# Five of eight key blocks transposed by transfers, and queries laid out in DRAM by half tiles: graph attention and graph convolution

## The chip, the core and the metric

The kernel runs on one core of a Trainium2 chip. The core has five engines with programs of their own: TensorE (PE in the profile; its weight loads are PEld) multiplies matrices and transposes, VectorE (DVE) and ScalarE (ACT) work on rows and can read the accumulators in PSUM, GpSimd (POOL) works on SBUF only, and SyncE (SP) issues transfers, which 16 DMA engines carry out. Engines wait for each other by semaphores. The metric is the device time of the kernel in microseconds, lower is better.

## The reference

x is 4096 nodes of 256 features, adj a 4096 x 4096 matrix of zeros and ones, both fp32. Layer 0 is attention with 8 heads of 64 features, masked by adj; layer 1 is a mean over neighbours. Each is followed by a residual sum and a layer norm.

```python
adj0 = jnp.maximum(adj, eye)
q, k, v = (einsum('nd,hdk->hnk', x, W) for W in (Wqs, Wks, Wvs))
scores = einsum('hqk,hmk->hqm', q, k) * kd ** -0.5 + 0.01 * eye - 1e16 * (1 - adj0)
x = layernorm(x + einsum('hqm,hmk,hko->qo', softmax(scores), v, Wo))
h_neigh = (adj / (adj.sum(axis=1, keepdims=True) + 1e-5)) @ x
x = layernorm(x + relu(h_neigh @ W_neigh.T + b_neigh + x @ W_self.T + b_self))
```

## The kernel before, in words

**Two halves of a number.** Most products are made in fp16 with each fp32 number split into a high half and a low half (the rest, low = x - high). Keys stand in kstack with high rows in partitions 0 to 63 and low rows in 64 to 127; queries are loaded twice, into both partition halves, as q_hi and q_lo.

**Setup, to 190 us.** TensorE transposes all of x (L527), then projects queries and keys (L542; four pairs of heads, eight blocks of 512 nodes each) and values (L551). ScalarE takes the high half out of PSUM (L776), VectorE the low half (L946, L949), into one of two staging buffers (stage). Each pair of heads is then written from there: query planes to DRAM (q_planes, L280, two transfers a pair), key planes into kstack (L301, four a pair). A buffer is taken again when its transfers have landed (pair_out).

**Attention, 190 to about 2525 us.** A tile is 128 query nodes, 32 tiles in all; the inner step is a head, called g in the code, 256 in all. The scores of a head are 128 x 4096, in four chunks of 1024, which are eight key blocks of 512. For each chunk TensorE makes scores (L567), VectorE adds the mask and takes a maximum (L982), ScalarE exponentiates (L791). For the product with the values the probabilities must stand transposed. Before, blocks 0 to 3 (chunks 0 and 1) are transposed by TensorE in fp32 (L587, four 128x128 a block); ScalarE copies each block's high half from PSUM to probT (L803) and VectorE subtracts the low half (L994). Chunks 2 and 3 are split first (the high plane by ScalarE, L798, or by GpSimd, L476; the low plane by GpSimd, L482) and transposed by SyncE's DMA_TRANSPOSE into crossT, four transfers of 256 KB a head (L321, L325). The value products are L598 (from probT) and L607 (from crossT). ScalarE's row_low (L809) and VectorE's L1009 finish the head. The functions named slot give each engine's order inside a head: TensorE works on head g and on the scores of g + 2.

**Once a tile.** GpSimd builds the next tile's mask (L444 to L467) from four adjacency pieces of 512 KB (L267), the attention output is transposed (L616) and projected (L624), y_tile is loaded and stored, and the next queries come in eight transfers of 64 KB (L288).

**Layer 1, to the end.** Adjacency is transposed on TensorE and multiplied (L723, L734). The change does not touch it.

The order is written out by hand; each engine's loop over tiles runs the same body with counts in registers. What sets it around the change: exp_ready in the order of chunks 3, 0, 2, 1; av_done, six a head, which frees crossT for SyncE; crossed, which frees the planes.

## Time and profile before

| | us |
|---|---|
| median of 3 runs | 2885.42 (2883.81 to 2886.10) |
| the profiled execution | 2883.65 |
| its span | 2881.9 |
| TensorE busy | 2846.1 (99%) |
| VectorE busy | 2260.5 (78%) |
| ScalarE busy | 2285.3 (79%) |
| GpSimd busy | 1561.1 (54%) |
| SyncE's DMA queue | 73.3% of 16 engines' time |

The profiled execution's time is 1.8 us more than its span. Busy is a union of intervals; a matmul's interval overlaps its neighbour's, so the cost of one in a row is better read from the distance of starts or from the chain of waits than from its mean duration. The granted TensorE clock is 0.999 of full speed over the whole span.

### The profile page before, as it was taken

The numbers are of one execution on the slowest core, as the hardware profiler recorded it, in microseconds if no ns is written. First come the engines' busy times: TensorE is split into PE (matmuls) and PEld (weight loads), VectorE is DVE, ScalarE is ACT, GpSimd is POOL, SyncE is SP. The second block draws the span as 40 slices with busy tenths as digits, with TensorE's granted clock in tenths as the row PEclk, the third lists the DMA queues.
The fourth block names the chain that finished last, engine by engine and source line by source line (L and its number), as shares of the span: only waits on it lengthen the run. The fifth ranks groups of instructions, "written<-read, shape, count | busy, mean of one in ns | idle before, by whom it ended". The sixth has DMA issues, their size and how long they took to land.

```text
span 2881.9 us, 82413 instructions
## 1 busy us (share of the span) xinstructions
PE 2846.1 (99%) x27656; PEld 2092.6 (73%) x27656; DVE 2260.5 (78%) x4807; ACT 2285.3 (79%) x3970; POOL 1561.1 (54%) x1094
## 2 busy tenths in 40 slices
PE   8999999999999999999999999999999999999999
PEld 4447777777777777777777777777777777745555
DVE  2358888888888888888888888888888888845555
ACT  3258888888888888888888888888888888846564
POOL 0016666666666666666666666666666666500000
PEclk9999999999999999999999999999999999999999
DMA  6628877777777777777777777777777777755674
GB/s 199 153 51 152 153 157 156 158 154 157 156 156 157 157 156 155 157 156 157 155 157 155 156 156 157 156 156 155 155 156 156 157 156 158 125 188 201 263 258 153
DMA packets 1210881, 462.95 MB, mean 161 GB/s; under 512 B 1162448, under 2 KB 1188304, under 8 KB 1204688
## 3 DMA queue, kind: packets, MB, share of 16 engines
q1 hardware_dynamic: 1210832, 462.33, 73.3%
q8 instruction: 27, 0.44, 0.1%
q14 instruction: 22, 0.18, 0.0%
HBM read 168.56 MB, written 16.78 MB: 64 GB/s over the span
## 4 chain that ended last, share of the span: by engine, by line
PE 93%; SPq 2%; DMA 2%; ACT 1%; POOL 1%; issue 1%; DVE 0%; POOLq 0%; DVEq 0%; ACTq 0%
PE banks L567 29%; PE banks L598 15%; PE banks L607 15%; PE banks L587 14%; PE banks L734 8%; PE banks L542 4%; PE banks L723 2%; PE banks L702 2%; PE banks L624 2%; PE banks L551 1%; SPq L325 1%; DMA flank<-in_adj_dram 1%; SPq L321 1%; POOL prob L482 1%; PE banks L616 0%
## 5 line engine op out<-in xcount | busy, mean ns | idle before, releaser
L982 DVE CUSTOM_DVE_ANT_0 prob<-banks,addmask 128x1024 f32<-128x1024 f32 x1024 | 1245.1, 1218 | 277.7 <-PE banks L567 171.4
L791 ACT ACTIVATE prob<-prob,neg_max 128x1024 f32<-128x1024 f32 x1024 | 1168.5, 1153 | 12.0 <-DVE neg_max L989 12.0
L482 POOL TENSOR_TENSOR prob<-prob,flank 128x1024 f16<-128x1024 f32 x512 | 1095.9, 2140 | 127.1 <-ACT flank L798 89.8
L994 DVE TENSOR_TENSOR probT<-banks,probT 128x512 f16<-128x512 f32 x1024 | 675.5, 681 | 31.5 <-ACT probT L803 31.4
L476 POOL CAST flank<-prob 128x1024 f16<-128x1024 f32 x256 | 265.4, 1037 | 750.6 <-ACT prob L791 747.2
L567 PE MATMUL banks<-kstack,q_hi 128*128 128x512 f16 x2048 | 609.3, 379 | 4.7 <-DVE chunk_max L982 2.7
L567 PE MATMUL banks<-kstack,q_lo 128*128 128x512 f16 x2048 | 609.2, 379 | 0.0
L598 PEld LDWEIGHTS banks<-vstack,probT 128*128 128x128 f16 x8192 | 509.7, 98 | 126.0 <-issue 10.8
L598 PE MATMUL banks<-vstack,probT 128*128 128x128 f16 x8192 | 582.7, 219 | 2.3 <-DVE probT L994 1.9
L803 ACT ACTIVATE probT<-banks 128x512 f16<-128x512 f32 x1024 | 555.2, 597 | 33.4 <-PE banks L587 1.0
L607 PE MATMUL banks<-vstack,crossT 128*128 128x128 f16 x8192 | 541.0, 219 | 4.5 <-DMA crossT<-prob 4.4
L607 PEld LDWEIGHTS banks<-vstack,crossT 128*128 128x128 f16 x8192 | 500.0, 98 | 58.6 <-DMA crossT<-prob 6.1
L587 PE MATMUL banks<-ident,prob 128*128 128x128 f32 x4096 | 533.9, 273 | 1.5 <-ACT prob L791 1.5
L587 PEld LDWEIGHTS banks<-ident,prob 128*128 128x128 f32 x4096 | 438.6, 140 | 1.9 <-ACT prob L791 1.7
L567 PEld LDWEIGHTS banks<-kstack,q_lo 128*128 128x128 f16 x2048 | 200.4, 98 | 241.6
L798 ACT ACTIVATE flank<-prob 128x1024 f16<-128x1024 f32 x256 | 271.6, 1061 | 2.0 <-DMA crossT<-prob 1.9
L809 ACT ACTIVATE row_low<-banks,inv_sum 128x64 f32<-128x64 f32 x256 | 80.4, 314 | 243.0 <-PE banks L598 243.0
L734 PE MATMUL banks<-vstack 128*128 128x512 f16 x1024 | 241.2, 379 | 0.0
L567 PEld LDWEIGHTS banks<-kstack,q_hi 128*128 128x128 f16 x2048 | 177.5, 98 | 74.3 <-DVE chunk_max L982 12.4
L791 ACT ACTIVATION_READ_ACCUMULATOR prob<-prob,neg_max 128x1 f32 x1024 | 208.9, 204 | 0.0
L734 PEld LDWEIGHTS banks<-vstack 128*128 128x128 f16 x1024 | 95.0, 98 | 91.6
L462 POOL TENSOR_SCALAR addmask<-flank 128x1024 f32<-128x1024 f32 x128 | 133.0, 1046 | 33.7 <-DMA flank<-in_adj_dram 23.5
(83 smaller groups left out, 1618.1 us busy)
## 6 DMA issues: line engine op xcount, KB each, us to landing
flank<-in_adj_dram SPq DMA_DIRECT2D x128, 512.0 KB, 4.3
addmask<-in_adj_dram SPq DMA_DIRECT2D x16, 2048.0 KB, 7.7
flank<-in_adj_dram SPq DMA_DIRECT2D x16, 2048.0 KB, 9.3
q_planes<-vstack SPq DMA_DIRECT2D x8, 1024.0 KB, 5.8
q_hi<-q_planes SPq DMA_DIRECT2D x128, 64.0 KB, 2.4
q_lo<-q_planes SPq DMA_DIRECT2D x128, 64.0 KB, 2.3
kstack<-vstack SPq DMA_DIRECT2D x16, 512.0 KB, 8.1
crossT<-flank SPq DMA_TRANSPOSE x512, 3.3
```

The lines of the kernel that those rows point to most:

```text
L476: pool.tensor_copy(high_plane[:, 1, :], prob[:, h % 2, 3 * CHUNK:N]).then_inc(plane_high_ready[1], 1)
L482: pool.tensor_tensor(low_plane(h, i), prob[:, h % 2, first:first + CHUNK], high_plane[:, i, :], ALU.subtract).then_inc(plane_low_ready[i], 1)
L567: mm = pe.matmul(score_ps[c % 2][:, b, :], q[:, h, :], kstack[:, h, c * CHUNK + b * SUB:c * CHUNK + (b + 1) * SUB], start=(part == 0), sto ...
L587: mm = pe.transpose(bank_of(s)[:, b * P:(b + 1) * P], prob[:, h % 2, m * P:(m + 1) * P], ident[:, :])
L598: mm = pe.matmul(av_ps, probT[:, s % NPT, b, part, :], vstack[:, h, s * BS + b, :], start=(s == 0 and b == 0 and part == 0), stop=(s == 2 ...
L607: mm = pe.matmul(av_ps, crossT[:, i, part, b, :], vstack[:, h, CROSS[i] * CB + b, :], start=False, stop=False)
L734: mm = pe.matmul(banks[:, 4 + i, :], adjT[i][:, m * P:(m + 1) * P], gsplit[:, m].rearrange("p s d -> p (s d)"), start=(m == 0), stop=(m == ...
L791: act.activation(cols, cols, ACT.Exp, bias=neg_max[:, h % 2:h % 2 + 1], accum_out=chunk_sum[:, h % 2, c:c + 1]).then_inc(exp_ready, 1)
L798: act.activation(high_plane[:, 0, :], prob[:, h % 2, 2 * CHUNK:3 * CHUNK], ACT.Copy).then_inc(plane_high_ready[0], 1)
L803: act.activation(probT[:, s % NPT, :, 0, :], bank_of(s).rearrange("p (b q) -> p b q", b=BS), ACT.Copy).then_inc(hi_ready, 1)
L982: dve.tensor_tensor_reduce(prob[:, h % 2, cols], score_ps[c % 2].rearrange("p b n -> p (b n)"), addmask[:, cols], 1.0, LOWEST, ALU.add, AL ...
L994: dve.tensor_tensor(probT[:, s % NPT, :, 1, :], bank_of(s).rearrange("p (b q) -> p b q", b=BS), probT[:, s % NPT, :, 0, :], ALU.subtract). ...
```

## The change

1. TensorE transposes blocks 0, 2 and 3 (TURNED). Block 1 (HALF) is split in SBUF: ScalarE writes its high plane (plane_half), GpSimd its low plane (half_low), both into the last 512 columns of the head's own prob row, and one more DMA_TRANSPOSE of 256 KB brings both planes into the new tile halfT (cross_half). Its products are half_values. The three banks and three probT buffers now belong to one block each.
2. The order inside a head changes on all engines: ScalarE exponentiates all four chunks of the next head in one slot, in the order 3, 2, 0, 1; the last product of a head no longer slips into the next slot; VectorE takes the maximum in the slot of the last chunk. GpSimd builds mask chunks in the order 0, 2, 1, 3, the last two a head later.
3. Queries stand in DRAM as q_tiles, in the layout in which half a tile (four heads) is taken, so a load is one contiguous transfer of 256 KB, two a tile. The second partition half is made by two DRAM-to-DRAM copies during setup, for which SyncE waits (q_doubled). They are written by 64 transfers of pieces of 256 bytes.
4. Queries are projected for 1024 nodes and all heads at a time, between the transposes of x; the first projection needs half of x.

The diff, cut:

```diff
+    TURNED = (0, 2, 3)
+    NPE = len(TURNED)
     CROSS = (2, 3)
+    HALF = 1
     CB = CHUNK // P
-    NPT = 3
-    NAV = NPE + len(CROSS)
-
-    EXP_COUNT = {3: 1, 0: 2, 2: 3, 1: 4}
+    NAV = NPE + len(CROSS) + 1
+
+    EXP_COUNT = {3: 1, 2: 2, 0: 3, 1: 4}
+    MASK_COUNT = {0: 1, 2: 2, 1: 3, 3: 4}
...
+    q_tiles = nc.dram_tensor("q_tiles", [T, 2, 2 * KD, 2, HH, P], F16, kind="Internal").ap()
...
+        def half_planes(h):
+
+            return prob[:, h % 2, N - SUB:N].bitcast(F16).rearrange("p (s n) -> p s n", s=2)
...
+        OUT_COUNT = (0, 256, 512, 576, 640)
...
-                for s in range(2):
-                    sp.dma_start(q_planes[s, j * P:(j + 1) * P, :], stage[:, j % 2, s, :]
-                                 ).then_inc(pair_out[j % 2], 16)
+                tiles = slice(j * T // 4, (j + 1) * T // 4)
+                for h in range(H):
+                    for s in range(2):
+                        sp.dma_start(q_tiles[tiles, h // HH, 0:KD, s, h % HH, :].rearrange("t k n -> k t n"),
+                                     stage[(h % 2) * KD:(h % 2 + 1) * KD, j % 2, s,
+                                           (h // 2) * CHUNK:(h // 2 + 1) * CHUNK].rearrange(
+                                               "k (t n) -> k t n", n=P)).then_inc(pair_out[j % 2], 16)
             def load_q(t, part):
-
-                heads = slice(part * HH * KD, (part + 1) * HH * KD)
-                for s, q in enumerate((q_hi, q_lo)):
-                    for half in range(2):
-                        sp.dma_start(q[half * KD:(half + 1) * KD, part * HH:(part + 1) * HH, :],
-                                     q_planes[s, heads, bass.ds(t * P, P)].rearrange(
-                                         "(h k) n -> k h n", k=KD)).then_inc(q_loaded[part], 16)
+                sp.dma_start(q_sb[:, part].rearrange("p s h n -> p (s h n)"),
+                             q_tiles[t, part].rearrange("k s h n -> k (s h n)")).then_inc(q_loaded[part], 16)
             for i in range(2):
                 sp.wait_ge(pair_out[i], OUT_COUNT[2])
+            for part in range(2):
+                sp.dma_start(q_tiles[:, part, KD:2 * KD].rearrange("t k s h n -> t (k s h n)"),
+                             q_tiles[:, part, 0:KD].rearrange("t k s h n -> t (k s h n)")).then_inc(q_doubled, 16)
+            sp.wait_ge(q_doubled, 32)
...
+            def cross_half(g, h):
+                wait_apart(sp, half_low_ready, g + 1)
+                if later(g, 1):
+                    wait_apart(sp, av_done, g * NAV)
+                sp.dma_start_transpose(halfT[:, :, :, :].rearrange("p s b q -> p (s b) q"),
+                                       half_planes(h).rearrange("p s n -> p (s n)")).then_inc(half_crossed, 16)
...
             def slot(t, h):
                 g1, h1, _ = head(t, h, 1)
-                g2, _, _ = head(t, h, 2)
                 in_tiles = later(t, 0)
                 more = in_tiles and (not isinstance(t, int) or t + 1 < T)
                 if live(g1):
+                    cross_high(g1, 1)
                     cross_low(g1, h1, 1)
+                if h == 5 and more:
+                    next_piece(t + 1, 3)
+                if live(g1):
                     cross_high(g1, 0)
                     cross_low(g1, h1, 0)
-                if h == 5 and more:
-                    next_piece(t + 1, 3)
+                    cross_half(g1, h1)
...
+            def half_low(g, h):
+                wait_apart(pool, half_high_ready, g + 1)
+                planes = half_planes(h)
+                pool.tensor_tensor(planes[:, 1, :], prob[:, h % 2, HALF * SUB:(HALF + 1) * SUB], planes[:, 0, :],
+                                   ALU.subtract).then_inc(half_low_ready, 1)
...
+                if h == 6 and more:
+                    write_mask(t + 1, 1, diagonal)
+                if live(g1):
+                    plane_low(g1, h1, 1)
                 if h == 6 and more:
                     write_mask(t + 1, 3, diagonal)
                 if live(g1):
                     plane_low(g1, h1, 0)
+                    half_low(g1, h1)
                 if h == 5 and more:
-                    write_mask(t + 1, 1, diagonal)
                     write_mask(t + 1, 2, diagonal)
             slot(-1, H - 1)
...
+            def queries(i):
+                pe.wait_ge(xT_emptied, 4 * i + 4)
+                for k in range(8):
+                    n = 8 * i + k
+                    if n >= 4:
+                        pe.wait_ge(kv_lo, n - 3)
+                    project_x(wq, 4 + n % 4, k // 2, 2 * i + k % 2)
+
+            turn_x(0)
+            turn_x(1)
             pe.wait_ge(wq_loaded, 16 * DC)
-            n = 0
-            for w in (wq, wk):
-                if n > 0:
-                    pe.wait_ge(wkv_loaded, 16 * 2 * DC)
-                for j in range(PAIRS):
-                    for m in range(NS):
-                        if n >= 8:
-                            pe.wait_ge(kv_lo, n - 7)
-                        for c in range(DC):
-                            mm = pe.matmul(banks[:, n % 8, :],
-                                           w[:, c, 2 * j:2 * j + 2, :].rearrange("p h k -> p (h k)"),
-                                           xT_all[:, c, m * SUB:(m + 1) * SUB],
-                                           start=(c == 0), stop=(c == DC - 1))
-                        mm.then_inc(kv_filled, 1)
-                        n += 1
+            for i in range(4):
+                queries(i)
+                if i < 2:
+                    turn_x(i + 2)
...
+            def half_values(g, h):
+
+                pe.wait_ge(half_crossed, 16 * (g + 1))
...
                 if live(g):
                     turn(g, h, t, 0)
                     turn(g, h, t, 1)
-                    turn(g, h, t, 2)
                 if live(g2):
                     scores(g2, h2, t2, 0)
                     scores(g2, h2, t2, 1)
                 if live(g):
+                    turn(g, h, t, 2)
                     values(g, h, 0)
-                    turn(g, h, t, 3)
                     cross_values(g, h, 1)
+                if live(g2):
+                    scores(g2, h2, t2, 2)
                 if live(g):
                     values(g, h, 1)
-                if live(g2):
-                    scores(g2, h2, t2, 2)
+                    cross_values(g, h, 0)
                 if h == 0 and tile_before:
                     turn_att(t - 1)
                 if h == 1 and tile_before:
                     project(t - 1)
-                if live(g):
-                    cross_values(g, h, 0)
                 if live(g2):
                     scores(g2, h2, t2, 3)
                 if live(g):
-                    values(g, h, 3)
+                    values(g, h, 2)
+                    half_values(g, h)
...
+            def plane_half(g, h):
+
+                act.wait_ge(exp_ready, g * NC + EXP_COUNT[0])
+                act.wait_ge(plane_low_ready[1], g + 1)
+                act.activation(half_planes(h)[:, 0, :], prob[:, h % 2, HALF * SUB:(HALF + 1) * SUB], ACT.Copy
+                               ).then_inc(half_high_ready, 1)
...
+                if live(g1):
+                    exps(g1, h1, 3)
+                if live(g):
                     high(g, 1)
+                if live(g1):
+                    exps(g1, h1, 2)
+                if live(g):
                     high(g, 2)
                 if live(g1):
-                    exps(g1, h1, 3)
+                    plane_high(g1, h1)
                     exps(g1, h1, 0)
+                    exps(g1, h1, 1)
+                if h == 0 and later(t, 1):
+                    take_turned(t - 1)
+                if live(g1):
+                    plane_half(g1, h1)
...
-                if live(g1):
-                    max_of_row(g1, h1)
-                if live(gb):
-                    keep_head(gb, hb, tb)
                 if h == 2 and later(t, 1):
                     y_stats(t - 1)
                 if live(g):
@@ -1032,25 +1106,26 @@
                 if live(g2):
                     add_mask(g2, h2, t2, 0)
                 if live(g):
+                    invert_sum(g, h)
                     low(g, 1)
-                    low(g, 2)
-                    sum_row(g, h)
                 if live(g2):
                     add_mask(g2, h2, t2, 1)
                 if live(g):
-                    invert_sum(g, h)
+                    low(g, 2)
                 if h == 2 and later(t, 1):
                     y_aggr(t - 1)
                 if h == 3 and later(t, 1):
                     y_keep(t - 1)
-                if live(g):
-                    low(g, 3)
                 if live(g2):
                     add_mask(g2, h2, t2, 2)
+                    add_mask(g2, h2, t2, 3)
+                    max_of_row(g2, h2)
+                if live(g):
+                    keep_head(g, h, t)
                 if h == 1 and later(t, 1):
                     add_output(t - 1)
-                if live(g2):
-                    add_mask(g2, h2, t2, 3)
+                if live(g1):
+                    sum_row(g1, h1)
```

**TensorE, one head of the first tile.** Before (L587 transposes, L567 scores, L598 and L607 value products):

```order
L587 MATMUL banks<-ident,prob 128x128 x12
L567 MATMUL banks<-kstack,q_hi 128x512 x2
L567 MATMUL banks<-kstack,q_lo 128x512 x2
L567 MATMUL banks<-kstack,q_hi 128x512 x2
L567 MATMUL banks<-kstack,q_lo 128x512 x2
L598 MATMUL banks<-vstack,probT 128x128 x8
L587 MATMUL banks<-ident,prob 128x128 x4
L607 MATMUL banks<-vstack,crossT 128x128 x16
L598 MATMUL banks<-vstack,probT 128x128 x8
L567 MATMUL banks<-kstack,q_hi 128x512 x2
L567 MATMUL banks<-kstack,q_lo 128x512 x2
L607 MATMUL banks<-vstack,crossT 128x128 x16
```

In the kernel after (L637 transposes, L619 scores, L648 and L665 value products, L657 those of block 1):

```order
L637 MATMUL banks<-ident,prob 128x128 x8
L619 MATMUL banks<-kstack,q_sb 128x512 x8
L637 MATMUL banks<-ident,prob 128x128 x4
L648 MATMUL banks<-vstack,probT 128x128 x8
L665 MATMUL banks<-vstack,crossT 128x128 x16
L619 MATMUL banks<-kstack,q_sb 128x512 x4
L648 MATMUL banks<-vstack,probT 128x128 x8
L665 MATMUL banks<-vstack,crossT 128x128 x16
L619 MATMUL banks<-kstack,q_sb 128x512 x4
L648 MATMUL banks<-vstack,probT 128x128 x8
L657 MATMUL banks<-vstack,halfT 128x128 x8
```

The twelve transposes at the head of the slot are eight, the third block's four come behind two chunks of scores, and none follow; eight products from halfT close the head.

**SyncE in the setup**, from the query planes to the key planes, before:

```order
L267 DMA flank<-in_adj_dram 128x1024 x4
L280 DMA q_planes<-vstack 128x4096 x8
L288 DMA q_hi<-q_planes 64x4x128 x2
L288 DMA q_lo<-q_planes 64x4x128 x2
L288 DMA q_hi<-q_planes 64x4x128 x2
L288 DMA q_lo<-q_planes 64x4x128 x2
L301 DMA kstack<-vstack 64x4096 x16
```

And after, where L299 writes the queries, L311 copies them within DRAM and L305 loads them:

```order
L284 DMA flank<-in_adj_dram 128x1024 x4
L299 DMA q_tiles<-vstack 64x8x128 x64
L311 DMA q_tiles<-q_tiles 32x2x32768 x2
L305 DMA q_sb<-q_tiles 128x1024 x2
L321 DMA kstack<-vstack 64x4096 x16
```

Eight large writes are 64 small ones, and the copies with their wait now stand ahead of the key planes (kstack).

**ScalarE, one head of the first tile.** Before (L791 exponentials, L803 copies out of PSUM, L798 the high plane of chunk 2):

```order
L809 ACTIVATE row_low<-banks,inv_sum 128x64
L803 ACTIVATE probT<-banks 128x4x128 x3
L791 ACTIVATE prob,chunk_sum<-prob,neg_max 128x1024 x3
L803 ACTIVATE probT<-banks 128x4x128
L798 ACTIVATE flank<-prob 128x1024
L791 ACTIVATE prob,chunk_sum<-prob,neg_max 128x1024
```

After (L855, L874 and L862 are the same three, L869 is plane_half, L880 row_low):

```order
L880 ACTIVATE row_low<-banks,inv_sum 128x64
L874 ACTIVATE probT<-banks 128x4x128
L855 ACTIVATE prob,chunk_sum<-prob,neg_max 128x1024
L874 ACTIVATE probT<-banks 128x4x128
L855 ACTIVATE prob,chunk_sum<-prob,neg_max 128x1024
L874 ACTIVATE probT<-banks 128x4x128
L862 ACTIVATE flank<-prob 128x1024
L855 ACTIVATE prob,chunk_sum<-prob,neg_max 128x1024 x2
L869 ACTIVATE prob<-prob 128x512
```

One of four copies is gone; the others stand between exponentials of the next head, and plane_half closes the slot.

## Rows read from the trace of the kernel before

**Rows 1.** Stretches: us, busy of PE, PEld, DVE, ACT, POOL, clock, DMA, GB/s.

```profile
1437.00:1509.70 72.70, 72.70 (x785) 57.24 (x783) 62.85 (x133) 63.44 (x115) 48.78 (x34) 1.00 0.79 157
400.00:2400.00 2000.00, 1999.39 (x21489) 1568.23 (x21487) 1727.71 (x3636) 1742.26 (x3114) 1345.64 (x937) 1.00 0.78 157
1418.10:1426.90 8.80, 8.80 (x98) 6.89 (x97) 7.01 (x16) 7.83 (x15) 7.09 (x7) 1.00 1.01 193
1462.10:1470.90 8.80, 8.80 (x100) 6.89 (x98) 7.79 (x17) 7.84 (x15) 5.33 (x4) 1.00 0.66 130
```

**Rows 2.** Chain of waits, one head in the tile loop: start us, us, what.

```profile
1409.29 1.31 PE banks L587 x12
1410.61 1.73 PE banks L567 x8
1412.33 0.45 PE banks L598 x8
1412.78 0.44 PE banks L587 x4
...
1418.08 1.32 PE banks L587 x12
```

**Rows 3.** Timeline of TensorE, output projection of two neighbouring tiles: start us, us, instruction.

```profile
1451.22 1.89 PE L624 MATMUL banks<-wreg 128*128 128x256 f32 x8
...
1523.66 1.89 PE L624 MATMUL banks<-wreg 128*128 128x256 f32 x8
```

**Rows 4.** Timeline of ScalarE within one head.

```profile
1418.11 0.31 ACT L809 ACTIVATE row_low<-banks,inv_sum 128x64 f32<-128x64 f32 x1 [0.83 <-PE banks L598]
1418.56 1.57 ACT L803 ACTIVATE probT<-banks 128x512 f16<-128x512 f32 x3
1420.00 1.16 ACT L791 ACTIVATE prob<-prob,neg_max 128x1024 f32<-128x1024 f32 x1
...
1423.88 1.06 ACT L798 ACTIVATE flank<-prob 128x1024 f16<-128x1024 f32 x1
1424.82 1.15 ACT L791 ACTIVATE prob<-prob,neg_max 128x1024 f32<-128x1024 f32 x1
```

**Rows 5.** The page, costliest groups: busy us, mean ns of one, idle before.

```profile
L982 DVE CUSTOM_DVE_ANT_0 prob<-banks,addmask 128x1024 f32<-128x1024 f32 x1024 | 1245.1, 1218 | 277.7 <-PE banks L567 171.4
L482 POOL TENSOR_TENSOR prob<-prob,flank 128x1024 f16<-128x1024 f32 x512 | 1095.9, 2140 | 127.1 <-ACT flank L798 89.8
L994 DVE TENSOR_TENSOR probT<-banks,probT 128x512 f16<-128x512 f32 x1024 | 675.5, 681 | 31.5 <-ACT probT L803 31.4
```

**Rows 6.** Tile crossT, all its transfers: us from issue to landing.

```profile
DMA to landing us min/median/max: 3.0/3.2/5.4
```

**Rows 7.** Timeline of SyncE's issues in the loop: start us, us, what.

```profile
1412.36 1.40 SPq L288 DMA_DIRECT2D q_hi<-q_planes  x2
...
1418.41 1.23 SPq L321 DMA_TRANSPOSE crossT<-flank  x1
1419.73 1.28 SPq L325 DMA_TRANSPOSE crossT<-prob  x1
...
1440.04 0.35 SPq L267 DMA_DIRECT2D flank<-in_adj_dram  x1
...
1442.85 2.05 SPq L325 DMA_TRANSPOSE crossT<-prob  x1
```

**Rows 8.** Timeline of TensorE at the start: last transposes of x, query projections.

```profile
15.78 6.06 PE L527 MATMUL banks<-ident,vstack 128*128 128x128 f32 x40 [1.11 <-DMA vstack<-in_x_dram]
22.84 55.20 PE L542 MATMUL banks<-prob,probT 128*128 128x512 f32 x128 [1.01 <-ACT prob L768]
```

**Rows 9.** Transfers at 36 to 80 us: GB/s in 40 equal slices.

```profile
GB/s 0 0 119 432 402 417 417 119 0 0 0 0 0 0 0 357 380 447 402 320 0 0 0 0 0 0 0 119 469 365 462 372 119 0 0 0 0 0 0 0
```

**Rows 10.** Timeline of SyncE at the start: a weight load of 1024 pieces.

```profile
16.58 1.10 SPq L260 DMA_DIRECT2D wreg<-in_L_gnn_Wks_dram  x1
```

**Rows 11.** The page, DMA issues: count, KB each, median us to landing.

```profile
kstack<-vstack SPq DMA_DIRECT2D x16, 512.0 KB, 8.1
```

More of the change, by code:

```diff
@@ L251, in _, with load_x @@
         def _(sp):
-            for i in range(4):
+            def load_x(i):
                 sp.dma_start(x_all[:, i * T // 4:(i + 1) * T // 4, :],
@@ L258, in _ @@
                              ).then_inc(wq_loaded, 16)
+            for i in range(1, 4):
+                load_x(i)
             for c in range(DC):
@@ new lines, in turn_x @@
+            def turn_x(i):
+                pe.wait_ge(x_loaded[i], 16)
+                for n in range(4):
+                    if i > 0:
+                        pe.wait_ge(xT_emptied, (i - 1) * 4 + n + 1)
+                    for b in range(BS):
+                        t = i * QT + (n % 2) * BS + b
+                        mm = pe.transpose(banks[:, n, b * P:(b + 1) * P],
+                                          x_all[:, t, (n // 2) * P:(n // 2 + 1) * P], ident[:, :])
+                    mm.then_inc(xT_filled, 1)
@@ new lines, in project_x @@
+            def project_x(w, n, j, m):
+                for c in range(DC):
+                    mm = pe.matmul(banks[:, n, :], w[:, c, 2 * j:2 * j + 2, :].rearrange("p h k -> p (h k)"),
+                                   xT_all[:, c, m * SUB:(m + 1) * SUB], start=(c == 0), stop=(c == DC - 1))
+                mm.then_inc(kv_filled, 1)
+            def queries(i):
[5 more added lines that the diff above has]
+                    project_x(wq, 4 + n % 4, k // 2, 2 * i + k % 2)
@@ L601, in values @@
+            def half_values(g, h):
+                pe.wait_ge(half_crossed, 16 * (g + 1))
+                for b in range(BS):
+                    for part in range(2):
+                        mm = pe.matmul(av_ps, halfT[:, part, b, :], vstack[:, h, HALF * BS + b, :],
+                                       start=False, stop=(b == BS - 1 and part == 1))
                 mm.then_inc(av_done, 1)
@@ L628, in slot @@
             def slot(t, h):
-                gb, hb, _ = head(t, h, -1)
                 g, _, _ = head(t, h, 0)
```

177 lines of the change are left out of this document (87 added, 90 removed).

## The prediction

> **What bounds the kernel now.** I read the busy shares first, then the chain of waits, then the stretches and the queues. Over 2000 us of the tile loop TensorE is busy 1999.39 us and no other engine more than 1742 [rows 1]. The reader should see in the chain that one head is a closed row of TensorE pieces [rows 2]: it begins at 1409.29 and the next at 1418.08, so a head takes 8.79 us. A tile of 8 heads is the distance of two output projections, 1523.66 - 1451.22 = 72.44 us [rows 3]. So a microsecond of TensorE work that leaves a head shortens the kernel by one, as long as nobody else becomes late. That second half is the real question, because VectorE (62.85 us), ScalarE (63.44) and the DMA engines (0.79, or 57.2 us) are each busy over 57 of a tile's 72.4 us [rows 1].
>
> **The loop, TensorE.** Twelve transposes take 1.31 us and four take 0.44 [rows 2], so one is 0.1097 us. Before there are 16 a head, after 12. The value products stay 64 a head (one block's eight now read halfT). Gain: 256 heads x 4 x 0.1097 = 112.3 us; a head becomes 8.35 us and a tile 72.44 - 3.51 = 68.93.
>
> **The loop, ScalarE.** It loses one copy out of PSUM (128x512) and gets plane_half, a 128x512 conversion inside SBUF. Three PSUM copies start 1.44 us before the next piece, 0.48 each; the 128x1024 conversion holds the engine 0.94 us until the next exponential [rows 4]. Plane_half has no row: between 0.47 (half of 0.94) and 0.94, I take 0.5, since its width is half. Sum of a head: 4 x 1.16 + 3 x 0.48 + 0.94 + 0.31 + 0.5 = 7.83 us, under 8.35. It is nothing beside TensorE, with 0.5 us to spare.
>
> **The loop, VectorE and GpSimd.** VectorE loses one subtraction of 0.68 us a head [rows 5], so its tile falls to 62.85 - 5.4 = 57.4 us. GpSimd gets half_low, 128x512, where the 128x1024 subtraction takes 2.14 [rows 5]; between 0.5 and 2.14, taken as 1.07. Its tile goes from 48.8 to 57.4 us of 68.9.
>
> **The loop, who is late.** I walk a head from TensorE's first transpose (0 us) by these durations. Scores of the head two on are finished at 1.75, 2.6, 5.25 and 7.45, the last product at 8.35. ScalarE: row_low from 0.05, first copy to 1.0, chunk 3 of the next head exponentiated by 2.2, chunk 2 by 3.8, high plane by 5.3, chunks 0 and 1 by 6.4 and 7.6, plane_half by 8.1. TensorE wants chunk 0 at 8.35 and chunk 1 at 8.8: 1.2 us or more in hand. VectorE's last masked chunk is done at 8.7 and its maximum is wanted at 9.35. GpSimd ends half_low at about 9.2. SyncE is held before the first transfer until 4.4 (the product that frees crossT) and then issues five transfers 1.3 us apart to 10.8; queued behind a waiting one are the others and the adjacency pieces. With a landing after 3.2 [rows 6] halfT is full at about 12.8 and wanted at 16.2; the cross transfers land 2.6 us or more ahead. In heads 4 to 6 GpSimd also builds the next mask, and the mask of chunk 1 now comes a head later, so VectorE is about 1.2 us late once a tile; that fits under the 1.3 to 1.6 us in hand. I put 3 us for it over the whole loop (bounds 0 and 30, 1 us a tile).
>
> **The loop, DMA.** A head without other traffic shows a share of 0.66 over 8.8 us for four transposing transfers, 1.45 us each [rows 1]. Eight more a tile add 11.6 us to 57.2: 68.8 of 68.93, full on paper. Against that, neighbours were issued 1.32 us apart [rows 7] and half of all landed within 3.2 us of issue, the worst in 5.4 [rows 6], so the engines passed one each 1.3 us without a growing queue. Forty at 1.32 make 52.8, four adjacency pieces perhaps 2 each: 61, under 68.9. The query loads go from eight issues a tile (two took 1.40 [rows 7]) to two of the plain kind (0.35 [rows 7]); their bytes stay. I take the engines as just sufficient, at no cost. The Trainium skill, DMA: Bandwidth & Descriptors, section Latency and other measured facts, gives a transposing DMA 261 GB/s in the non-contiguous case; by it one of 256 KB would be an estimated 1.0 us and the engines far from full. No row here goes that fast, so the rows decide.
>
> **The setup.** Four edits on one path. (a) Queries begin after half of x instead of all. The last forty transposes took 6.06 us, 0.15 each, and the projection ran from 22.84 for 55.20 to 78.04 [rows 8]. It may now begin at about 15; with 32 transposes in between (4.8) it ends at 75: -3 us. A pair of heads' worth (1024 nodes) then comes every 16.2 us. (b) Each of these is written by 16 DMAs of 512 pieces instead of two. 256 pieces cost 0.70 us of issue [rows 7], 1024 pieces 1.10 [rows 10]; 512 lie between, I take 0.85, or 13.6 us per 16, inside 16.2. (At 1.33 they would not fit.) The last set goes out from 76.4 to 90 and has landed at 92. (c) Then two DRAM-to-DRAM copies read and write 8.4 MB, and SyncE waits for them. No row shows such a copy. Below, the 1 MB planes at 417 GB/s [rows 9]: 20 us. Above, the loop's small pieces, 157 GB/s at a share of 0.79 [rows 1], so 199 when full: 42. I take 28, nearer the fast row since its pieces are large too: done at 122. (d) Only then can SyncE send the key planes (8.1 us to landing [rows 11]), which free ScalarE's staging buffer at about 131 for the third key pair. TensorE projects two key pairs by 75 + 27.6 = 102.6 (13.8 a pair, a quarter of 55.20) and fills eight banks by 116.4. It then stands until about 132: +16. Setup together: +13, from -3 (the copy hidden) to +47 (copy 42, issue 1.33).
>
> The Trainium skill, the same page and section, says that copies whose rows lie 512 KiB apart in HBM ran at 207 GB/s. The copied halves lie exactly 512 KB apart from tile to tile. By that rule the copies would take an estimated 41 us, the setup +26 and the kernel 2801 us. No run here shows it.
>
> **The sum.** 2883.65 - 112.3 + 13 + 3 = 2787 us for the profiled execution; the median of the runs is 1.8 us higher, so 2789.
>
> **The rivals.** One: the handovers ScalarE, GpSimd, SyncE, DMA come late in the heads with masks and pieces, about 1.5 to 2 us a tile. For it: a transfer behind an adjacency piece took 2.05 us to issue [rows 7], and one landed after 5.4 [rows 6]. Against it: 2.6 us and more in hand. At 1.8 us for 32 tiles, +58: 2845. Two, the other side: the DMA engines become the bound. The work is 68.8 us a tile; it decides from a reachable share of 68.8 / 72.44 = 0.95 on. At 0.94 a tile takes 73.2, +0.75 over before for 32 tiles, +24, and with the setup 2922. For it: the sum above, and the adjacency head already at 1.01 [rows 1]. Against it: that same 1.01 was reached, at 193 GB/s against 130. Three: the DRAM copy is quick or hidden, the setup costs nothing, TensorE alone decides: 2774. Four, that the change doesn't do what it says: transposes might be hidden beside weight loads, so that removing them gives less. But they stand one after another in the chain at 0.11 each [rows 2], so I give it no chance of its own.
>
> **How the numbers follow.** The forecast of 2789 has 0.66, rival one 0.16, rival two 0.10, rival three 0.08. The range runs from 2772, the setup hidden, to 2850, which takes in a slow copy (+14, 2803, or 2823 with slow issue) and rival one; outside are rival two and the far end of one, together under 2 in 10. The likeliest case alone spans 2774 to 2823. A change of 0.2% is 5.8 us, about what a measurement can tell. Faster holds the forecast, one and three less a little for a worse one: 0.89; within 0.2% 0.01; slower 0.10.
>
> **What would show it.** Right: tile distance 68.9 to 69.1 us, TensorE still busy over 99% of the loop, transposes 3072 instead of 4096 there, no transfer landing later than about 6 us, plane_half at 0.5 and half_low at 1.1, and one gap of TensorE in the key projections of 5 to 45 us, released by the key planes. Wrong: a tile over 70 with TensorE waiting for crossT, halfT or an exponential; a DMA share near 1 with landing times that grow; gaps in the query projections behind the 64 writes; or no gap at all in the keys.

## The result: slower, 3155.68 us against 2885.59

The changed kernel takes 3155.68 us (four runs between 3152.88 and 3174.6). Before took 2885.59 (2883.81 to 2886.1). The ratio is 1.0951, with an interval of 1.0919 to 1.0983. The prediction was 2789, with a range up to 2850: the sign is wrong. The profiled execution has a span of 3155.1 us.

From the page of the changed kernel: the span, the busy times, one of the DMA queues, the chain that ended last.

```profile
span 3155.1 us, 84187 instructions
...
PE 2869.7 (91%) x26632; PEld 2043.8 (65%) x26632; DVE 2112.0 (67%) x4551; ACT 2290.8 (73%) x3970; POOL 1845.4 (58%) x1350
...
q8 instruction: 287, 4.70, 0.6%
...
PE 56%; SPq 16%; issue 11%; DMA 9%; POOL 5%; ACT 2%; DVE 0%; POOLq 0%; ACTq 0%; DVEq 0%
```

The same queue and the chain on the page of the kernel before:

```profile
q8 instruction: 27, 0.44, 0.1%
...
PE 93%; SPq 2%; DMA 2%; ACT 1%; POOL 1%; issue 1%; DVE 0%; POOLq 0%; DVEq 0%; ACTq 0%
```

Two lines point at the cause. The chain now has 11% "issue", time in which an engine waited for nothing that the profile shows; TensorE was 93% of the chain before and is 56%. This line alone would not do: the last version below has 9% "issue" in its chain and not this fault. The other line is the surer one. q8, one of the two queues that bring the engines instructions (the other, q14, moved 24 packets and 22 before), moved 287 packets where it moved 27. Its share of 0.6% looks like nothing, which is why it is easily passed over. 4.70 MB in 287 packets is 16 KB a packet.

Stretches of the changed kernel, with the columns of [rows 1]: 2000 us of the loop, one tile, and a short piece at the beginning of a tile's first head.

```profile
400.00:2400.00 2000.00, 1809.21 (x18429) 1366.92 (x18427) 1432.22 (x3055) 1564.31 (x2785) 1422.51 (x1040) 0.94 0.97 167
1530.90:1612.39 81.49, 72.86 (x752) 55.08 (x749) 58.18 (x125) 63.36 (x114) 57.65 (x43) 0.96 0.96 168
1512.00:1518.70 6.70, 4.65 (x16) 2.48 (x17) 2.64 (x6) 2.99 (x7) 3.16 (x2) 0.50 0.95 166
```

Where [rows 1] had TensorE busy for 1999.39 of 2000 us, it is now busy for 1809.21, and at a lower clock. Its timeline over the first head of a tile and the end of that tile and the next (start us, us, instruction, idle time before it and its releaser) shows where:

```profile
1510.80 1.09 PE L637 MATMUL banks<-ident,prob 128*128 128x128 f32 x8 [2.98 <-issue]
1514.05 3.60 PE L619 MATMUL banks<-kstack,q_sb 128*128 128x512 f16 x8 [2.15 <-issue]
...
1530.90 1.95 PE L682 MATMUL banks<-wreg 128*128 128x256 f32 x8
1534.43 1.04 PE L637 MATMUL banks<-ident,prob 128*128 128x128 f32 x8
1542.78 1.04 PE L637 MATMUL banks<-ident,prob 128*128 128x128 f32 x8
...
1577.40 1.07 PE L665 MATMUL banks<-vstack,crossT 128*128 128x128 f16 x16 [2.40 <-DMA crossT<-prob]
...
1612.39 1.95 PE L682 MATMUL banks<-wreg 128*128 128x256 f32 x8
```

The output projections (L682) answer to [rows 3]: 1612.39 - 1530.90 = 81.5 us a tile, not 72.44 and not 68.9. The two heads shown in the quiet part of the tile begin 8.35 us apart (1542.78 - 1534.43), exactly what the prediction's arithmetic gave. Between 1530.90 and 1612.39 the loss sits in two places. The first is a tile's first head (the rows show it for the tile before): two idle times of 2.98 and 2.15 us that end by "issue", and then eight score products that take 3.60 us instead of the usual 1.89, at a granted clock of 0.50, the lower of the two levels, 1.2 GHz; it falls within the second idle time and stays low to 1518.7. The second is the heads behind the adjacency pieces, where the products from crossT stand for 2.40 us. All waits of TensorE of these kinds, over the whole run (total us, times, longest):

```profile
PE banks L637 <- issue: 88.5, 29, 3.7
PE banks L665 <- DMA crossT<-prob: 84.8, 59, 4.1
PE banks L619 <- issue: 60.3, 29, 2.7
```

The two that end by "issue" come twenty-nine times each: once for each jump back to the start of TensorE's tile loop. The DMA view of the one tile from 1530.90 to 1612.39 has this line in it; the same view of a tile before (1451.22 to 1523.66) has no line of this queue at all:

```profile
q8 instruction: 9, 0.15, 0.8%
```

Nine packets a tile, and 29 x 9 + 27 = 288, against 287 on the page.

### The profile page after: what moved, and what is told of

It is laid out like the page before. It is cut to its first block, busy times and chain, and to the rows that moved or that the text cites. A ratio compares the mean times of both kernels' runs of the same rounds, so it can differ in the third digit from the quotient of the medians.

```text
span 3155.1 us, 84187 instructions
## 1 busy us (share of the span) xinstructions
PE 2869.7 (91%) x26632; PEld 2043.8 (65%) x26632; DVE 2112.0 (67%) x4551; ACT 2290.8 (73%) x3970; POOL 1845.4 (58%) x1350
## 4 chain that ended last, share of the span: by engine, by line
PE 56%; SPq 16%; issue 11%; DMA 9%; POOL 5%; ACT 2%; DVE 0%; POOLq 0%; ACTq 0%; DVEq 0%
PE banks L619 17%; PE banks L665 8%; DMA crossT<-prob 7%; PE banks L788 7%; PE banks L637 7%; PE banks L648 6%; SPq L341 5%; SPq L345 5%; POOL prob L511 3%; PE banks L574 2%; SPq L351 2%; PE banks L657 2%; PE banks L777 2%; PE banks L682 2%; ACT prob L855 2%
## 5 line engine op out<-in xcount | busy, mean ns | idle before, releaser
L855 ACT ACTIVATE prob<-prob,neg_max 128x1024 f32<-128x1024 f32 x1024 | 1166.0, 1141 | 7.2 <-DVE neg_max L1069 7.2
L619 PE MATMUL banks<-kstack,q_sb 128*128 128x512 f16 x4096 | 1072.4, 397 | 63.3 <-issue 60.3
L619 PEld LDWEIGHTS banks<-kstack,q_sb 128*128 128x128 f16 x4096 | 392.1, 101 | 417.8 <-issue 126.4
L665 PE MATMUL banks<-vstack,crossT 128*128 128x128 f16 x8192 | 554.3, 222 | 85.0 <-DMA crossT<-prob 84.8
L874 ACT ACTIVATE probT<-banks 128x512 f16<-128x512 f32 x768 | 451.7, 588 | 226.6 <-PE banks L637 208.2
L1074 DVE TENSOR_TENSOR probT<-banks,probT 128x512 f16<-128x512 f32 x768 | 523.9, 682 | 112.3 <-ACT probT L874 103.5
L665 PEld LDWEIGHTS banks<-vstack,crossT 128*128 128x128 f16 x8192 | 488.0, 99 | 96.2 <-DMA crossT<-prob 95.6
L637 PE MATMUL banks<-ident,prob 128*128 128x128 f32 x3072 | 451.8, 283 | 95.1 <-issue 88.5
L648 PEld LDWEIGHTS banks<-vstack,probT 128*128 128x128 f16 x6144 | 419.4, 100 | 131.4 <-issue 8.8
L648 PE MATMUL banks<-vstack,probT 128*128 128x128 f16 x6144 | 480.3, 222 | 1.8 <-DVE probT L1074 1.8
L637 PEld LDWEIGHTS banks<-ident,prob 128*128 128x128 f32 x3072 | 362.1, 145 | 169.5 <-issue 106.3
L862 ACT ACTIVATE flank<-prob 128x1024 f16<-128x1024 f32 x256 | 270.4, 1056 | 187.8 <-DMA crossT<-prob 186.5
L517 POOL TENSOR_TENSOR prob<-prob 128x512 f16<-128x512 f32 x256 | 296.7, 1159 | 137.1 <-ACT prob L869 136.6
L855 ACT ACTIVATION_READ_ACCUMULATOR prob<-prob,neg_max 128x1 f32 x1024 | 197.0, 192 | 0.0
L880 ACT ACTIVATE row_low<-banks,inv_sum 128x64 f32<-128x64 f32 x256 | 78.6, 307 | 120.6 <-PE banks L657 118.9
L869 ACT ACTIVATE prob<-prob 128x512 f16<-128x512 f32 x256 | 158.3, 618 | 0.0
L657 PE MATMUL banks<-vstack,halfT 128*128 128x128 f16 x2048 | 158.1, 221 | 0.0
```

What stands on the lines that cost most here:

```text
L517: pool.tensor_tensor(planes[:, 1, :], prob[:, h % 2, HALF * SUB:(HALF + 1) * SUB], planes[:, 0, :], ALU.subtract).then_inc(half_low_ready, 1)
L619: mm = pe.matmul(score_ps[c % 2][:, b, :], q_sb[:, h // HH, part, h % HH, :], kstack[:, h, c * CHUNK + b * SUB:c * CHUNK + (b + 1) * SUB], ...
L637: mm = pe.transpose(bank_of(k)[:, b * P:(b + 1) * P], prob[:, h % 2, m * P:(m + 1) * P], ident[:, :])
L648: mm = pe.matmul(av_ps, probT[:, k, b, part, :], vstack[:, h, TURNED[k] * BS + b, :], start=(k == 0 and b == 0 and part == 0), stop=False)
L665: mm = pe.matmul(av_ps, crossT[:, i, part, b, :], vstack[:, h, CROSS[i] * CB + b, :], start=False, stop=False)
L855: act.activation(cols, cols, ACT.Exp, bias=neg_max[:, h % 2:h % 2 + 1], accum_out=chunk_sum[:, h % 2, c:c + 1]).then_inc(exp_ready, 1)
```

## What was asked of the chip

```
         begins   ends   length   in packets of 256 (16 KB of 64 bytes)
before    2506    4138    1632    6.4
after     2478    4083    1605    6.3
```

A body of 6.3 or 6.4 packets touches seven or eight of them, depending on where it begins. After is shorter, but begins 28 instructions earlier. If theory one holds, moving the code by the right few instructions must cure it, and moving it by one whole packet must not.

**Moving after's code by 64.** A wait that is met at once, written 128 times ahead of TensorE's first one; the built program has 64 instructions more for it:

```
+            for _n in range(128):
+                pe.wait_ge(const_ready, 1)
```

> The kernel after, with 64 more instructions (waits that are already met) ahead of TensorE's program, so that its tile loop stands 64 instructions later in the code. Theory A: after loses about 8 us a tile because TensorE's loop body no longer stays in its instruction store and is read again every tile through the DMA engines (287 instruction packets against 27); whether it stays depends on where the body lies against 16 KB blocks (256 instructions). The body fills 6.3 blocks; shifted by 64 it touches 7 blocks instead of 8. Expected: instruction packets back to about 30, no 'issue' gaps of TensorE, a time between 2800 us (if the late transfers go too, since each code packet holds up one engine) and 2900 us (if 4.6 us a tile of waits for crossT remain). Rival B: the gaps are the price of the new order or of full DMA queues: packets still about 290, 3155 us. Rival C: the packets go, but the DMA engines are the bound and the time stays over 3050.

Measured: 2840.04 us (2837.66 to 2849.76), ratio to before 0.9852 (0.9832 to 0.9872). A wait that never waits, which computes nothing, takes 316 us off, and the edit with it is 1.5% faster than before. From its page:

```profile
span 2836.9 us, 84251 instructions
...
q8 instruction: 27, 0.44, 0.1%
```

Its busy times, its stretch of 2000 us in the loop, its wait for crossT, and the output projections of two neighbouring tiles in TensorE's timeline:

```profile
PE 2751.5 (97%) x26632; PEld 1992.4 (70%) x26632; DVE 2099.2 (74%) x4551; ACT 2292.0 (81%) x3970; POOL 1845.0 (65%) x1350
```

```profile
400.00:2400.00 2000.00, 1972.87 (x21274) 1526.58 (x21272) 1640.04 (x3528) 1806.34 (x3215) 1642.23 (x1201) 1.00 0.96 191
```

```profile
PE banks L667 <- DMA crossT<-prob: 34.0, 36, 3.0
```

```profile
1508.35 1.95 PE L684 MATMUL banks<-wreg 128*128 128x256 f32 x8
...
1578.77 1.95 PE L684 MATMUL banks<-wreg 128*128 128x256 f32 x8
```

The 27 packets are back, the clock is 1.00, no wait of TensorE in the loop ends by "issue", and a tile takes 70.42 us. The same forty transposing transfers a tile are there, so the rival cannot hold the main loss.

**Moving it by 256**, one whole packet (the same lines, 512 waits).

> The same with 256 more instructions, exactly one block of 16 KB: the body lies against the blocks as in after. Theory A: about 290 instruction packets and the gaps again, about 3155 us plus up to 15 us for the waits at the start. If any shift cured it (because of the start alone, or because a longer program is laid out otherwise), the packets would be about 30.

Measured: 3182.0 us, one run. From its page, and below it TensorE's waits:

```profile
span 3180.3 us, 84443 instructions
...
q8 instruction: 288, 4.72, 0.6%
```

```profile
PE banks L639 <- issue: 87.6, 29, 4.0
PE banks L621 <- issue: 61.8, 29, 2.9
```

Back at 288 packets and the same two waits, 29 times. So it is not "a few instructions more" or a delay at the start that helps, but the place within a packet. (The 256 have a price of their own at the start, where TensorE begins at 29.49 us; it puts the time some 12 us above the end of what was expected.)

**Moving before's code by 192** (384 waits ahead of the unchanged kernel).

> The kernel before, with 192 more instructions ahead of TensorE's program, nothing else. Theory A: its body of 6.4 blocks now touches 8 blocks, so it is read again every tile: about 280 instruction packets instead of 27, and a gap of TensorE at each tile's start. The DMA engines are freer (0.79), so the fetches are quicker: 3 to 8 us a tile, 2985 to 3130 us. Rival B (it is the changed order or full queues): 27 packets, 2884 us plus up to 10 us for the waits.

Measured: 3066.13 us, one run. From its page, then its stretch of the loop, then its waits:

```profile
span 3064.4 us, 82605 instructions
...
q8 instruction: 289, 4.73, 0.7%
```

```profile
400.00:2400.00 2000.00, 1897.16 (x19864) 1474.33 (x19862) 1604.08 (x3363) 1622.66 (x2879) 1245.06 (x870) 0.98 0.80 146
```

```profile
PE banks L600 <- issue: 84.3, 29, 3.5
```

The kernel before, with no line of its loop touched, now shows the same thing. Its scores begin 10.0 us later (200.48 instead of 190.46), since TensorE first runs the 192; the rest, (3064.4 - 2881.9 - 10.0) / 29 = 5.9 us for each jump back, is the price of the code in this kernel at this place. It shows one wait by "issue" a turn, where after has two.

**Moving after's code by 28**: that is what lies between the two loops' beginnings, so with it after begins where before does, and, ending earlier, can touch no packet more. Theory one is bound to call it enough.

> The kernel after with 28 more instructions ahead of TensorE's program. Counted by instructions, before's tile loop begins 2506 instructions into TensorE's program and ends at 4138, after's begins at 2478 and ends at 4083. Since after's ends earlier, it can touch one block more only if a block boundary lies among the 28 instructions between the two beginnings. With 28 more it begins where before's does: theory A expects about 30 instruction packets and about 2840 us; if the store needs room in another way (a boundary elsewhere), about 290 and 3155.

Measured: 2832.39 us, one run. From its page:

```profile
span 2830.6 us, 84215 instructions
...
q8 instruction: 27, 0.44, 0.1%
```

Twenty-eight are enough. (This, the 256 and the 192 are single runs; four runs of after lie within 21.7 us of each other, and the effects read here are 180 us or more.) All six kernels fit one picture: with one unknown offset of the whole program, anywhere between 54 and 81 instructions, before and the two versions of after moved by 28 and 64 touch seven packets, and after, after moved by 256 and before moved by 192 touch eight. That seven stay and eight don't is inferred from this agreement and from the nine packets a tile (eight, and one read ahead); no run counted the packets held. The Trainium skill, Runtime: NRT & Kernel Launch, section Instruction fetch mechanics, gives TensorE's store as 128 KiB refilled in 16 KiB blocks of 256 instructions, which is eight blocks: the trace agrees on the block (16 KB a packet). The same section also says that the store is only two such lines of 16 KiB, that prefetch is purely sequential, that crossing a block boundary is mostly hidden, and that a taken branch to a place outside the two-page window stalls until the page is fetched. By that rule the loop would be read again in every one of these kernels, and the 27 packets of before contradict it. Where the loop is read again, the stall behind the branch is there (2.98 us above), but the boundary is not hidden: any offset of 54 to 81 puts a boundary 1 to 28 instructions behind the beginning of after's loop, and after eight transposes, 16 instructions, comes the second idle time, 2.15 us. In before moved by 192 it lies 37 to 64 behind, and there is no second one.

**What is left: the setup.** With the code out of the way I moved the two DRAM copies, SyncE's wait for them and the first query loads behind the key planes, on top of the 64 instructions:

```
-            for part in range(2):
-                sp.dma_start(q_tiles[:, part, KD:2 * KD].rearrange("t k s h n -> t (k s h n)"),
-                             q_tiles[:, part, 0:KD].rearrange("t k s h n -> t (k s h n)")).then_inc(q_doubled, 16)
-            sp.wait_ge(q_doubled, 32)
-            for part in range(2):
-                load_q(0, part)
...
+            for part in range(2):
+                sp.dma_start(q_tiles[:, part, KD:2 * KD].rearrange("t k s h n -> t (k s h n)"),
+                             q_tiles[:, part, 0:KD].rearrange("t k s h n -> t (k s h n)")).then_inc(q_doubled, 16)
+            sp.wait_ge(q_doubled, 32)
+            for part in range(2):
+                load_q(0, part)
```

> The kernel after with the 64 instructions of a_pad64, and the two DRAM-to-DRAM copies, their wait and the first query loads moved behind the key planes. In a_pad64 TensorE stands 17.2 us in the key projections because the key planes are sent only behind those copies. Theory: the copies were the cause; nobody needs the queries before the first scores at about 190 us, and the DMA engines are nearly idle while the values are projected. The gap of 17.2 us goes to under 3, and the time from 2840 to about 2824. Rival: the 64 query transfers or their small pieces hold back the key planes anyway: the gap stays over 10 us and the time over 2833.

Measured: 2819.89 us (2817.32 to 2825.54), ratio 0.9773 (0.9757 to 0.979). TensorE's timeline, first the kernel with the 64 instructions, then this one:

```profile
131.50 16.44 PE L576 MATMUL banks<-prob,wreg 128*128 128x512 f32 x32 [17.17 <-DVE vstack L1027]
...
204.78 1.90 PE L621 MATMUL banks<-kstack,q_sb 128*128 128x512 f16 x8 [1.42 <-DVE vstack L1031]
```

```profile
72.11 55.10 PE L576 MATMUL banks<-prob,wreg 128*128 128x512 f32 x128
...
184.04 1.90 PE L621 MATMUL banks<-kstack,q_sb 128*128 128x512 f16 x8 [1.41 <-DVE vstack L1031]
```

The gap of 17.17 us is gone, and the first scores begin 20.7 us earlier; of the 3.6 us beyond the gap 2.5 are the slow products behind it (32 in 16.44 us where 13.90 is usual). This is the best complete kernel of the study, and it beats before by 2.3%.

**What is left: the loop.** A tile still takes 70.42 us where 68.93 were forecast, and TensorE waits for crossT. Three tries. First, head 5's adjacency piece behind that head's five transposing transfers instead of among them (with the 64 instructions):

```
-                if h == 5 and more:
-                    next_piece(t + 1, 3)
...
+                if h == 5 and more:
+                    next_piece(t + 1, 3)
```

> The kernel after with the 64 instructions of a_pad64, and in head 5 the adjacency piece of 512 KB is sent after the five transposing transfers of the head instead of between the second and the third. In a_pad64 a tile takes 70.3 us instead of the 68.9 of TensorE's own work; most of what is lost is one wait of TensorE for crossT in the head after this piece. Theory: the piece in front of two urgent transfers is the cause: a tile loses 0.6 to 0.9 us less, 2840 to about 2815 to 2820. Rival: the DMA engines are too full (0.96), so the wait only moves or the mask of chunk 3 comes too late: within 8 us of 2840, or slower.

Measured: 2872.43 us (2862.25 to 2875.29), 0.994 (0.9919 to 0.9961): slower by 32 us than without it. Its waits:

```profile
PE banks L621 <- DVE chunk_max L1064: 59.0, 56, 3.0
...
POOL addmask L491 <- DMA flank<-in_adj_dram: 58.6, 30, 3.5
...
PE banks L667 <- DMA crossT<-prob: 7.9, 8, 1.8
```

The wait for crossT fell from 34.0 to 7.9 us, and a new and larger one came: the piece feeds the mask of chunk 3, GpSimd now waits for it once a tile, VectorE gets the mask late, and TensorE's scores find their banks occupied. One tile in the middle takes 71.84 us. The theory put on record (2815 to 2820) failed here, and its rival came about.

Second, the pieces made small: from the second tile on each loads only the first 128 of its 1024 columns, so the masks, and the output, are not the reference's.

```
-                sp.dma_start(landing[:, c % 3, :], adj_rows[t][:, c * CHUNK:(c + 1) * CHUNK]).then_inc(piece_loaded[c], 16)
+                n = CHUNK if isinstance(t, int) and t == 0 else P
+                sp.dma_start(landing[:, c % 3, 0:n], adj_rows[t][:, c * CHUNK:c * CHUNK + n]).then_inc(piece_loaded[c], 16)
```

> The kernel after with the 64 instructions of a_pad64; from the second tile on each adjacency piece is loaded only in its first 128 of 1024 columns, so the output is not the reference's. It takes away 1.75 MB of a tile's 13.5 MB of transfers and no instruction of another engine. Theory (transfers late by load): the waits for crossT go and a tile comes to 68.9 to 69.1 us, 2795 us or so. Rival (the handovers of ScalarE and GpSimd are late by themselves in heads 4 to 6, by the masks' work): a tile stays over 70 us.

Measured: 2800.9 us, one run. Its stretch of the loop, its wait for crossT and two output projections:

```profile
400.00:2400.00 2000.00, 1996.29 (x21577) 1549.03 (x21576) 1657.20 (x3577) 1831.37 (x3261) 1659.72 (x1210) 1.00 0.86 167
```

```profile
PE banks L668 <- DMA crossT<-prob: 4.5, 5, 2.0
```

```profile
1207.10 1.95 PE L685 MATMUL banks<-wreg 128*128 128x256 f32 x8
...
1276.39 1.95 PE L685 MATMUL banks<-wreg 128*128 128x256 f32 x8
```

The DMA share falls from 0.96 to 0.86, TensorE is busy for 1996.29 of 2000 us, and a tile takes 69.29. So the remaining waits hang on the bytes of the pieces, and the handovers of ScalarE and GpSimd, unchanged here, are not late by themselves: 37 us in all (2836.9 - 2799.2, less 0.8 in the setup). Whether it is the full engines throughout or the one large transfer ahead of the urgent ones, this run does not separate; the try before says that its place matters (34.0 to 7.9 us).

Third, on top of the best kernel, the piece one place earlier, ahead of the head's last cross transfer:

```
-                    cross_low(g1, h1, 1)
...
+                if live(g1):
+                    cross_low(g1, h1, 1)
```

> a_keys with the adjacency piece of head 5 sent one place earlier: behind the first transposing transfer instead of behind the second. In a_pad64 and a_keys the piece stands right before the two transfers of chunk 2, for which TensorE waits 0.7 us in the next head and which ScalarE needs for its high plane; the low plane of chunk 3 has more in hand. Theory (what matters is how long a queue the two transfers of chunk 2 find in front of them, and the mask must not come later): a tile loses 0.3 to 0.6 us less, 2820 to 2803 to 2812. Rival (a full queue passes the delay on wherever the piece stands): 2820 within 5.

Measured: 2826.98 us (2820.33 to 2828.72), 0.9798 (0.9782 to 0.9814). Its waits:

```profile
PE banks L668 <- DMA crossT<-prob: 19.6, 31, 2.2
PE banks L622 <- DVE chunk_max L1065: 19.4, 33, 1.1
```

And its chain, with 27 packets on q8:

```profile
PE 57%; SPq 12%; issue 9%; POOL 9%; DMA 9%; ACT 3%; POOLq 1%; DVE 0%; DVEq 0%; ACTq 0%
```

The wait for crossT shrinks from 35.9 to 19.6 us, and 19.4 of waits for VectorE's maxima, which weren't among the best kernel's first, stand beside it. The profiled spans are 2818.6 and 2818.1, and the median is 7 us above the best kernel's: no gain, where 2803 to 2812 was expected. In both tries the wait for crossT shrank and a wait for the maxima, behind the masks, grew: moving the piece only chose what came late.

## Why the prediction was wrong, step by step

**The missing step.** The prediction priced instructions, transfers and handovers, and was silent on the code itself: its sum, 2883.65 - 112.3 + 13 + 3, has no term for it. It never asked where TensorE's loop lies in the code. Its "rival four", that the change doesn't do what it says, was thought of only for the transposes. The price of the missing step is the difference of the two profiled executions that differ by 64 instructions: 3155.1 - 2836.9 = 318 us, or 11.0 for each of 29 jumps. Of these the two waits by "issue" are (88.5 + 60.3) / 29 = 5.1; later landings, by the growth of the crossT wait alone, (84.8 - 34.0) / 29 = 1.8; and TensorE is busy longer with the same 26632 matmuls, (2869.7 - 2751.5) / 29 = 4.1. That makes 11.0. The longer busy time goes with the clock: within the 2000 us stretch the granted clock stood at the lower level for 225 us in after and not at all with the 64 instructions, behind the waits at the loop's start and behind some of those for crossT. The eight score products alone are 3.60 - 1.89 = 1.7 of it.

Under the kernel before the same fault cost 5.9. It has one wait by "issue" a turn, 84.3 / 29 = 2.9, its TensorE is busy (2902.4 - 2846.1) / 29 = 1.9 longer, and it stood at the lower level for 82 us of the stretch. Its DMA share was 0.80 instead of 0.97, but its loop also began at another place within a packet, and no run changes one without the other. So how much of the difference is fuller DMA engines is not shown. The code packets themselves took no longer from start to end in the fuller kernel (median 0.96 us in after's loop, 1.02 in that of before moved by 192).

**The loop, TensorE (-112.3 us).** Right. Heads of 8.35 us in the quiet part of a tile; with the small pieces a whole tile is 69.29 against 68.93.

**The loop, ScalarE, VectorE, GpSimd.** Right within what they had to bear. These rows of after's page (busy us, mean ns of one, idle before) answer to [rows 5]:

```profile
L517 POOL TENSOR_TENSOR prob<-prob 128x512 f16<-128x512 f32 x256 | 296.7, 1159 | 137.1 <-ACT prob L869 136.6
...
L869 ACT ACTIVATE prob<-prob 128x512 f16<-128x512 f32 x256 | 158.3, 618 | 0.0
```

Half_low takes 1.16 us (taken 1.07), plane_half 0.62 (taken 0.5, between 0.47 and 0.94). A tile's VectorE is busy 58.2 us (57.4), GpSimd 57.7 (57.4), ScalarE 63.4, or 7.92 a head (7.83).

**The loop, who is late (+3 us), and the DMA engines ("just sufficient, at no cost").** Mis-sized, both the same error. With the code in place a tile takes 70.42 us instead of 68.93, which over 32 tiles is 48 us where the sum had 3. The work of the engines was sized well: 0.96 x 70.42 = 67.6 us a tile, near the 68.8 worked out and far from the 61 that I set against it. What failed is the conclusion: I walked one quiet head with a landing after 3.2 us [rows 6] and gave the heads with pieces the same hand of 2.6 us. At a share of 0.96 the worst landing is 6.2 us, and crossT is late 36 times. The prediction's threshold for the engines was wrong as well: 68.8 / 72.44 = 0.95 is the share at which a tile is as slow as before's, while they cost something from 68.8 / 68.93, nearly 1, down. The range between, in which the result with the code in place lies, had no rival of its own. Rival one was right about size (48 against its 58), though I gave it 0.16, and a version with the code in place ends at 2840, inside the range. Rival two, that the engines alone make it slower than before, didn't come about.

**The setup (+13 us).** Right in the sum, and for the copies and the gap; the rest is partly luck. The first scores start at 204.40 instead of 190.46: +13.9. From after's timelines of SyncE and TensorE:

```profile
29.00 56.54 SPq L299 DMA_DIRECT2D q_tiles<-vstack  x64
87.49 1.30 SPq L311 DMA_DIRECT2D q_tiles<-q_tiles  x2
115.71 0.82 SPq L305 DMA_DIRECT2D q_sb<-q_tiles  x2
116.57 36.81 SPq L321 DMA_DIRECT2D kstack<-vstack  x16
```

```profile
72.15 41.36 PE L574 MATMUL banks<-prob,wreg 128*128 128x512 f32 x96
...
130.39 17.00 PE L574 MATMUL banks<-prob,wreg 128*128 128x512 f32 x32 [16.88 <-DVE vstack L1025]
```

SyncE is held from 88.8 to 115.7, 27 us, where 28 were taken for the copies, and the gap is 16.88 where 16 were. TensorE's queries begin at 13.72 (about 15). But the writes of the queries held SyncE 0.65 us each (median) where 0.85 was taken, so the copies ended at 115.7 and not at 122; and the key planes then freed the buffer after 13 us, at 129.0, where 9 were taken. TensorE's keys began 5.7 us earlier than before's (72.15 against 77.88) where 3 were forecast, and the products behind the gap took 17.00 us for the usual 13.90. These errors nearly cancel. The figure of the Trainium skill (DMA: Bandwidth & Descriptors, section Latency and other measured facts) for rows 512 KiB apart, by which the copies would have taken an estimated 41 us, was not borne out by these copies, whose rows are 128 KB long where the page's are 16 KiB.

## What to carry over

Where a change adds or removes instructions ahead of or inside a hot loop with much code (1605 instructions here), look first at the number of packets on the instruction queue: a count that grows by the same few for each turn of the loop means the code is read again, and idle time that ends by "issue" at the loop's start shows a part of what it costs (5.1 of 11.0 us here). Here it was cured by moving the code by 28 or 64 instructions and not by 256, so time a version with and without such padding before the edit itself is judged; a verdict on the edit alone would here have been "9.5% slower" for one that, moved by 64 instructions, is 1.5% faster. And where DMA engines come out at 96% of a tile or more, the few microseconds in hand of a quiet head are not in hand elsewhere.

## What was not expected of the hardware

- A loop of 1605 TensorE instructions runs without reading its code again or reads 9 packets of 16 KB a turn, by where it begins: 28 instructions of shift decide between 2832 and 3156 us, and the shorter loop of the two kernels was the one that was hit.
- Reading the code again costs 5.9 us a turn in the kernel before, with one idle time, and 11.0 in the one after, with two; 1.9 and 4.1 of it are TensorE's longer busy time, most of it the clock: around the two idle times of 2.98 and 2.15 us the granted clock stood at 0.50 for 6.7 us.
- Padding ahead of the program is cheap at 64 instructions and not at 256, which put TensorE's first work from about 7 to 29.49 us.
